# Norm, gate and selection work placed elsewhere on VectorE, and the two segments' probability products interleaved

### What is the reference?

```
for each segment:                        # 32 of them
    p       = softmax(mask(q k^T / sqrt(128)))
    att_dot = p @ v
    att_mem = sigma(q) @ mem / (sigma(q) @ z)         # sigma = elu + 1
    delta   = v - sigma(k) @ mem / (sigma(k) @ z)
    mem    += sigma(k)^T @ delta;   z += sum of sigma(k)
    out     = (beta * att_mem + (1 - beta) * att_dot) @ Wo
x1 = x + out
n  = layernorm(x1)
scores = sigmoid(n @ gate_w^T) + bias    # 32 experts in 4 groups
the best 2 groups (by the sum of their two best), the best 4 experts in them, weights
each expert takes its first 64 tokens in order; expert MLPs, shared MLP, result added to x1
```

### What was edited?

- The last two Newton rounds and the normalization of `x1` go from the end of step g = 0 into three places of step g = 1.
- The gate's steps are spread over g = 2 and g = 3: scores and group sums stand earlier in g = 2, the masked copy and its eight largest (now a function of its own, `gate_top`) stand in g = 3.
- `attend` goes through the heads with both segments of each in turn, waits for both segments' values before it begins, and signals once instead of twice; those that wait for it count accordingly.
- In the first block the splits of the later weights stand earlier, on ScalarE and on VectorE.
- In the last block 8 of the 16 pieces of `earliest` are issued in the steps (15 before), and 8 behind them (1 before).

```diff
--- before.py
+++ after.py
@@ -590,7 +590,7 @@
 
         def values_attended(n, seg):
             if n:
-                pool.wait_ge(s["av_mm"], 2 * (n - 1) + seg + 1)
+                pool.wait_ge(s["av_mm"], n)
             pool.wait_ge(s["vb_ready"], 2 * n + seg + 1)
             nc.gpsimd.tensor_tensor(vo[:, seg, :, :], val[:, seg, :, :], dl[seg][:, :, 0:DK],
                                     ALU.subtract).then_inc(s["vo_ready"], 1)
@@ -799,6 +799,8 @@
                 act.wait_ge(s["s_shifted"], n + 1)
                 nc.scalar.activation(sm[:, :, :], sm[:, :, :], ACT.Exp, scale=KSCALE
                                      ).then_inc(s["s_exp"], 1)
+                if first and g + 2 < NG:
+                    split_hi(g + 2, 0)
                 if not nxt:
                     shared_silu(0, 0)
                 if n:
@@ -806,6 +808,9 @@
                 if nxt:
                     for h in range(2):
                         queries(n + 1, h)
+                if first and g + 2 < NG:
+                    split_hi(g + 2, 1)
+                    split_hi(g + 2, 2)
                 if g == 1 and not first:
                     side_x1t(blk)
                 if g == 2 and not last:
@@ -818,9 +823,6 @@
                                      bank_s[:, :], ACT.Copy).then_inc(s["pt_ready"], 1)
                 if nxt:
                     values(n + 1, 1)
-                if first and g + 2 < NG:
-                    for i in range(3):
-                        split_hi(g + 2, i)
                 if g == 1 and not first:
                     logits_exp(blk)
                 if g == 2 and not last:
@@ -1016,8 +1018,8 @@
             ins.then_inc(s["mem_ready"], 1)
 
         def attended(n):
+            dve.wait_ge(s["av_mm"], n + 1)
             for seg in range(2):
-                dve.wait_ge(s["av_mm"], 2 * n + seg + 1)
                 dve.wait_ge(s["am_ready"], 2 * n + seg + 1)
                 t = (am[0][:, n % 2] if seg == 0 else am[1][:, 0]).rearrange("p j d -> p (j d)")
                 nc.vector.tensor_tensor(t, t, seg_bank[seg][:, :], ALU.add
@@ -1083,6 +1085,10 @@
                                  scb[:, :, :].rearrange("p b (g e) -> p b g e", g=GR),
                                  gm[:, :, :].unsqueeze(3).to_broadcast([128, B, GR, GE]), ALU.mult))
             link(v.tensor_scalar_add(tmpx[:, :, 0:E], tmpa[:, :, :], 0.0), True)
+
+        def gate_top(blk):
+
+            link, v = gate_link(blk, 11), nc.vector
             for b in range(B):
                 ins = v.max(ttop[:, b, :], tmpx[:, b, 0:E])
             link(ins)
@@ -1217,8 +1223,22 @@
                 dve.wait_ge(s["s_masked"], n + 1)
                 nc.vector.tensor_reduce(smx[:, :], sm[:, :, :], axis=AX.X, op=ALU.max
                                         ).then_inc(s["s_max"], 1)
+
+                if g == 1 and not first:
+                    x1_newton(blk, 1, 1)
+                if g == 3 and not first:
+                    gate_best(blk)
                 if nxt:
                     sigma_k(n + 1, 0)
+
+                if g == 1 and not first:
+                    x1_newton(blk, 2, 1)
+                if g == 2 and not first:
+                    gate_scores(blk)
+                if g == 3 and not first:
+                    gate_top(blk)
+                if last:
+                    earliest((1, 1, 0, 0)[g])
                 state_last(n, g, 0)
                 if nxt:
                     sigma_k(n + 1, 1)
@@ -1230,39 +1250,42 @@
                 dve.wait_ge(s["s_inv"], 2 * n + 1)
                 nc.vector.reciprocal(sinv[:, :], ssum[:, :]).then_inc(s["s_inv"], 1)
 
+
+                if first and g + 2 < NG:
+                    split_lo(g + 2, 0)
                 if g == 0 and not last:
                     x_stats(blk + 2)
+                if g == 1 and not first:
+                    x1_apply(blk)
                 if g == 2 and not first:
-                    gate_scores(blk)
+                    gate_group_sums(blk)
                 if g == 3 and not first:
                     gate_picks(blk)
                 if last:
-                    earliest((0, 1, 2, 2)[g])
+                    earliest((1, 0, 0, 0)[g])
                 delta(n, 1, nxt)
 
                 if nxt:
                     for h in range(2):
                         sigma_q(n + 1, h)
+
                 if first and g + 2 < NG:
-                    for i in range(3):
-                        split_lo(g + 2, i)
+                    split_lo(g + 2, 1)
+                    split_lo(g + 2, 2)
                 if g == 0 and not first:
                     residual(blk)
                     x1_stats(blk)
-                    x1_newton(blk, 0, NEWTONS)
-                    x1_apply(blk)
+                    x1_newton(blk, 0, 1)
                 if g == 1 and not last:
                     x_newton(blk + 2, 0, NEWTONS)
                     x_apply()
                 if g == 2 and not first:
-                    gate_group_sums(blk)
                     gate_groups(blk)
-                    gate_best(blk)
                 if g == 3 and not first:
                     gate_weights(blk)
                     picks(blk)
                 if last:
-                    earliest((1, 3, 3, 3)[g])
+                    earliest((0, 2, 2, 1)[g])
                 if g == 2 and not last:
                     xt_lo_part(blk + 2)
                 if nxt:
@@ -1271,7 +1294,7 @@
 
         blocks(dve, body)
         attended(NT - 1)
-        earliest(1)
+        earliest(ROUNDS)
         dve.wait_ge(s["list_step"], 2 * ROUNDS)
         for q in range(4):
             ins = nc.vector.tensor_copy(mid[:, q * CAP:(q + 1) * CAP],
@@ -1291,6 +1314,7 @@
         gate_group_sums(NBLK)
         gate_groups(NBLK)
         gate_best(NBLK)
+        gate_top(NBLK)
         gate_picks(NBLK)
         gate_weights(NBLK)
         picks(NBLK)
@@ -1528,17 +1552,17 @@
             pe.wait_ge(s["pt_ready"], n + 1)
             if not more:
                 pe.wait_ge(s["att_ready"], 2 * n)
-            for seg in range(2):
-                pe.wait_ge(s["vo_ready"], 2 * n + seg + 1)
-                if more:
-                    pe.wait_ge(s["v_ready"], 2 * (n + 1) + seg + 1)
-                for j in range(HG):
+            pe.wait_ge(s["vo_ready"], 2 * n + 2)
+            if more:
+                pe.wait_ge(s["v_ready"], 2 * (n + 1) + 2)
+            for j in range(HG):
+                for seg in range(2):
                     for b in range(B):
                         half = b if seg == 0 else 1 - b
                         ins = mm(seg_bank[seg][ROWS[half], j * DK:(j + 1) * DK],
                                  pt[ROWS[b], j, seg, :], vo[ROWS[b], seg, j, :],
                                  start=True, stop=True)
-                ins.then_inc(s["av_mm"], 1)
+            ins.then_inc(s["av_mm"], 1)
 
         def attended_transposes(n):
             for seg in range(2):
```

### Where does the old version spend its time?

One profiled execution on the slowest core, in us unless ns is written; L12 is line 12 of the kernel. 1 busy time (PEld: TensorE's weight loads), 2 busy tenths in 40 slices (PEclk: granted clock), 3 DMA queues, 4 the chain that ended last, 5 costly groups with the idle time before them and its releaser, 6 DMA issues.

```text
span 1786.9 us, 42724 instructions
## 1 busy us (share of the span) xinstructions
PE 1675.2 (94%) x17190; PEld 1468.4 (82%) x17190; DVE 1204.0 (67%) x3508; ACT 890.8 (50%) x1955; POOL 503.9 (28%) x438
## 2 busy tenths in 40 slices
PE   7799999999999999999999999999999999987998
PEld 6698888889888888888888888888888888875555
DVE  6665857675775757675776858576766757577554
ACT  6464646365653646365654646454655635442131
POOL 2332323232332323232322323232322323120251
PEclk9899999999999999999999999999999999988999
DMA  6102121202102120202112021212012020224957
GB/s 191 27 20 72 34 71 31 80 31 56 44 29 74 35 66 31 80 31 59 40 39 72 27 72 33 72 31 74 25 47 64 27 72 27 82 83 147 306 121 212
DMA packets 121780, 122.06 MB, mean 68 GB/s; under 512 B 24032, under 2 KB 101296, under 8 KB 121456
## 3 DMA queue, kind: packets, MB, share of 16 engines
q1 hardware_dynamic: 118224, 113.52, 21.2%
q0 software_dynamic: 3328, 5.81, 1.6%
q10 hardware_dynamic: 32, 0.01, 0.0%
HBM read 94.90 MB, written 24.40 MB: 67 GB/s over the span
## 4 chain that ended last, share of the span: by engine, by line
PE 80%; DVE 15%; issue 4%; ACT 1%; DMA 0%; DVEq 0%; ACTq 0%
PE bank_p L1449 22%; PE bank_v L1567 13%; PE chain_k L1500 5%; PE chain_q L1500 5%; PE chain_k L1522 4%; PE bank_s L1470 4%; PE chain L1500 3%; PE bank_a L1457 3%; PE bank_v L1457 3%; PE bank_v L1549 2%; PE bank_a L1549 2%; PE bank_p L1480 2%; PE bank_p L1624 1%; PE bank_a L1538 1%; DVE rows_place L944 1%
## 5 line engine op out<-in xcount | busy, mean ns | idle before, releaser
L588 POOL TENSOR_TENSOR step_place<-step_place 128x512 f32<-128x512 f32 x128 | 165.0, 1289 | 581.4 <-ACT step_place L734 429.0
L756 ACT ACTIVATE step_place<-chain_q,step_place 128x128 f32<-128x128 f32 x384 | 113.0, 367 | 336.0 <-DVE step_place L988 336.0
L1567 PE MATMUL bank_v<-step_place 128*128 128x256 f32 x1024 | 228.2, 384 | 0.7 <-ACT step_place L767 0.7
L1449 PE MATMUL bank_p<-xt_hi,w_hi 128*128 128x256 f32 x1024 | 220.4, 297 | 2.9 <-DVE w_lo L909 2.3
L1567 PEld LDWEIGHTS bank_v<-step_place 128*128 128x128 f32 x1024 | 195.3, 192 | 30.1 <-issue 2.6
L1449 PE MATMUL bank_p<-xt_hi,w_lo 128*128 128x256 f32 x1024 | 206.6, 283 | 0.0
L1449 PE MATMUL bank_p<-xt_lo,w_hi 128*128 128x256 f32 x1024 | 206.6, 283 | 0.0
L1449 PEld LDWEIGHTS bank_p<-xt_hi,w_hi 128*128 128x128 f32 x1024 | 158.9, 192 | 22.4 <-issue 14.2
L595 POOL TENSOR_TENSOR step_place<-step_place 128x512 f32<-128x512 f32 x128 | 160.7, 1275 | 0.0
L1449 PEld LDWEIGHTS bank_p<-xt_hi,w_lo 128*128 128x128 f32 x1024 | 160.0, 192 | 0.0
L1449 PEld LDWEIGHTS bank_p<-xt_lo,w_hi 128*128 128x128 f32 x1024 | 159.9, 192 | 0.0
(11 more groups left out here) (219 smaller groups left out, 4080.5 us busy)
## 6 DMA issues: line engine op xcount, KB each, us to landing
step_place<-in_L_attn_Wo_dram SPq DMA_DIRECT2D x128, 256.0 KB, 2.7
step_place<-beta_all SPq DMA_DIRECT2D x64, 256.0 KB, 3.3
expert_place<-in_L_ffn_w_dram SPq DMA_DIRECT2D x24, 512.0 KB, 8.2
expert_sums<-zero SPq DMA_DIRECT2D x16, 272.0 KB, 5.0
expert_rows<-rows_place SPq DMA_DIRECT2D x15, 288.0 KB, 2.3
step_place<-in_L_attn_x_dram SPq DMA_DIRECT2D x16, 256.0 KB, 2.8
turned<-in_L_attn_x_dram SPq DMA_DIRECT2D x16, 256.0 KB, 3.7
x_rows<-rows_place SPq DMA_DIRECT2D x16, 256.0 KB, 2.8
```

The source lines that it names most:

```text
L588: nc.gpsimd.tensor_tensor(dl[seg][:, :, 0:DK], val[:, seg, :, :], beta_rows[:, :, :], ALU.mult).then_inc(s["vb_ready"], 1)
L756: ins = nc.scalar.activation(to[:, j, :], t[:, at:at + DK], ACT.Copy, scale=rd[:, seg, r:r + 1])
L1449: ins = mm(out, w[:, g, m, c, col], x[:, c, :, :].rearrange("p s t -> p (s t)"), start=i == 0, stop=i == len(parts) - 1)
L1567: ins = mm(bank_v[:, b * D:(b + 1) * D], att[:, b * PIECES + i, :], wo[:, i % WR, :], start=(i == 0 and b == 0), stop=(i == PIECES - 1), s ...
```

### What were the times without the change?

| | |
|---|---|
| time, median of 3 runs | 1784.16 us (1783.76 to 1785.04) |
| profiled execution, its own time | 1788.71 us |
| profiled execution, span | 1786.9 us |
| TensorE busy (PE) | 1675.2 us, 94% |
| VectorE busy (DVE) | 1204.0 us, 67% |
| ScalarE busy (ACT) | 890.8 us, 50% |
| GpSimd busy (POOL) | 503.9 us, 28% |
| mean granted TensorE clock | 0.982 |
| chain that ended last | PE 80%, DVE 15%, issue 4%, ACT 1% |

### Faster or slower?

Run time went down by 6.4%.

The changed kernel takes 1669.91 us (median of 4 runs, 1668.99 to 1671.39), the kernel before, timed beside it, 1783.96 us (1783.09 to 1785.04): a ratio of 0.9361, with a 95% interval of 0.9345 to 0.9377, or 114 us less. The lower end of the predicted range, 1680 us, lies 10 us above the measured time.

What follows compares the result with a forecast made beforehand. The prediction took TensorE, busy 94% of the span between head and tail, as the limit. Its terms, -70 - 35 + 6 + 4 = -95 us, gave 1689 us; with some kept back it said 1700 us, range 1680 to 1738.

Steps and rivals of the forecast that it cites:

- The wait before the scores: TensorE's 32 waits for VectorE before the scores, 79.4 us, in the first and third steps: 70 us should go.
- The product: Interleaved product of probabilities and values: 32 records in about 0.9 us instead of 1.58; 0.55 us times 63 steps, 35 us.
- overflowing gaps: Steps receiving VectorE's moved work: sigma of the keys comes late where gaps overflow; 0.4 us a block, 6 us charged.
- waits that would only show once these were gone: Reserve for waits hidden behind the removed ones: the forecast went from 1689 us to 1700.
- The end of the run: Eight selections of about 1.1 us move behind the steps into 4.1 us of idle time: 4 us longer.
- The first block: Weight splits placed earlier there may cost or save a few us; no term in the sum.
- The strongest way to slower: Alternating four array quarters breaks the pairing of two: product 3.4 us, +115 us, about 1839 us; slower had chance 0.03.

### Why was the prediction right on the waits and the product and fell 30 us short?

**The main cause.** TensorE limited the kernel, and its only regular waits, 32 of 79.4 us in all, stood before the scores, behind VectorE's norm and gate work. Moving that work alone took the kernel from 1785.7 to 1707.7 us, 78 of the 114 us. The interleaved product of probabilities and values then gave 28 us (1707.7 to 1679.9 us with moves and product, the two ends as before), and the two ends of the run, the first block's weight splits and the last block's selection, 10 us (to 1669.9 us). The kernel before took 1784.0 us beside the changed kernel and 1785.7 or 1786.0 us beside the others, so such differences hold to about 2 us.

**The wait before the scores: right.** The prediction took 70 of its 79.4 us away. It fell to 7.0 us with the whole change, and to 14.3 us with the moves alone. One part of it was overlooked: at the end of the third step the wait was 2.15 us, and the split of x in front of it took 1.51 us while GpSimd subtracted beside it, and 0.69 us in every kernel in which the moved work let it run before GpSimd. The moves took away 0.82 us there besides the moved instructions themselves.

**The product: right, a little high.** The interleaving was put at 0.55 us in 63 steps, 35 us. It is 0.48 us (1.52 to 1.04 us from the first matmul of the product to the scores), 31 us in 64 steps; putting the order back cost 33 us. The pace had been read where two segments already overlapped in the kernel before, and it held for all 32 records. The Trainium skill says the same ("TensorEngine Tiling (Array Packing)", Tiling Modes): a split into 64x64 gives four tiles, and different ones load weights and multiply in parallel; by the records, which start four each 0.11 us, the trace agrees.

**The step that failed: the sum had no term for TensorE's clock.** The prediction took the waits to cost their own length and no more. But a wait of 2.15 us or more was often followed by about 3.4 us at 1.2 GHz instead of 2.4 (once 6.8 us), which cost another 1.3 to 1.6 us (2.6 us that once). Longer waits brought it more often: none of 14 waits of 1.66 us, none of 13 waits of 1.81 us (but the one of 2.94 us that stood in their place), 4 of 14 at about 2.15 us (one of the four was 3.29 us), 10 of 14 at 2.50 us, 14 of 14 at about 2.64 us (one of them was 3.77 us). Length is not all: of 14 waits of 2.29 us (one of 3.42 us among them), 7 brought it with the norm alone put back, and 1 of 14 with the product alone, where other waits stand between them; what decides there stays open. In the four kernels without these waits (the changed one, with the product in order, with the ends put back, and the moves alone) there was none in 56 blocks. The moves alone show it in the time: 65 us less of waits gave 78 us, and TensorE's busy time for the same matmuls fell by 18.7 us (1675.2 to 1656.5 us). With idle work on VectorE that put the waits back into the changed kernel, 60 us of them cost 77 us, and the busy time rose by 16.5 us (1624.2 to 1640.7 us). The Trainium skill has the rule behind it ("TensorE: Matmul & The Clock Gate", What's actually happening): the clock is set by how busy the engine has been of late. The traces agree. By these runs the sum lacked 13 to 19 us, and the mean granted clock of 0.982 before was the hint.

**The rest of the shortfall: charges for costs that did not come.** The prediction charged 6 us for overflowing gaps in the steps that receive the work. VectorE did run later there: the first of the two sigmas of the keys ended 0.7 us later in these steps. But it held TensorE up by 1.9 us in the whole run, against 0.6 before, and with the moves alone the two receiving steps were as long as before to 0.02 us. It also kept 11 us back for waits that would only show once these were gone. Between 120 and 1400 us the changed kernel's TensorE is busy without a gap at full clock, so there were none. These two charges, 17 us, and the missing 13 to 19 us for the clock, less 2 to 4 us that the product was put too high, come to 26 to 34 us; the measured time is 30 us below the predicted 1700.

**The end of the run: about even.** The prediction charged 4 us for eight selections moved behind the steps. The last block's norm did come 4.2 us later for TensorE (a wait of 5.9 instead of 1.7 us), but from the scores of the last step to the end the changed kernel takes 182.4 us, with the selection put back 183.1 us. The first block, which was left at "a few us" either way, gave most of what the two ends are worth: 8.3 us, since the splits had held up VectorE before two scores and three half-speed stretches in the first 100 us have become one.

**Why no rival came true.** The strongest way to slower was that taking turns among four quarters of the array would break the pairing of two and bring about 1839 us. It does not: the product got faster in every step. But the product alone was worth nothing, 1786.9 against 1786.0 us. In two of four steps the next wait took the gain, and longer waits brought ten more half-speed stretches, which took the rest. Had the change been judged by its parts, this one would have been thrown away; behind the moves it is worth 28 us.

### What carries over to other kernels?

Price a wait of the limiting TensorE by the granted clock behind it too: look in windows at the few us behind the longest waits, and add what they lose. Shortening TensorE's work ahead of a wait makes that wait longer and can cost clock; take the wait away first, and then measure the shortening again. Work of an engine that is not the bottleneck is worth moving even into gaps it overfills, as long as what the limiting engine needs from those gaps has slack.

### What was not expected of the hardware?

- The half-speed stretches behind waits can be regular: in the kernel with the product alone one came in each of blocks 1 to 14, behind a wait of 2.64 us (once 3.77 us).
- A stretch can begin behind the wait: with the waits put back, one was at full clock from 877.20 to 878 us, after 2.50 us of waiting, and at half from 878 us.
- Matmuls of different quarters of the array do not start in program order: in the kernel before, at the end of a step g = 2, records of the second segment's product in `bank_v` at 994.25 us start before records of the first segment's in `bank_a` at 994.30 us, though all of the first segment stands ahead in the program.
- Slow VectorE instructions stood beside GpSimd's work. In each of the eight kernels' traces 134 to 138 of them took more than twice the shortest of their kind and over 0.3 us more, and GpSimd was busy during every one; one of 0.17 us took 1.25 us at 947.63 us before, beside a GpSimd multiplication from 947.57 to 948.85 us.
- The split of x (128x512) took 1.51 us in all 28 cases in which GpSimd's subtraction ran beside it (blocks 1 to 14 of the kernel before and of the one with the product alone), and 0.69 us in the other 92 of blocks 0 to 14 of the eight kernels: in 91 of them GpSimd did nothing meanwhile, in one it began to multiply 0.15 us before the split's end. No run changed GpSimd's work alone, so it is not shown how GpSimd slows VectorE.
